# Attention scores made twice, by tokens and by keys, instead of transposed probabilities

### What is the reference?

```python
x = x + _L0_xattn_ref(ctx, ctx, _layernorm(x), ...)        # one head, 120 keys
# L0 ffn: self-attention, projections mixed from 4 experts by a gate per batch
q = moe_proj(Wq, bq).reshape(B, T, H, D)                   # H = 16, D = 8; k, v alike
scores = jnp.einsum('bthd,bshd->bhts', q, k) / np.sqrt(D)
attn = jax.nn.softmax(scores, axis=-1)
out = jnp.einsum('bhts,bshd->bthd', attn, v).reshape(B, T, C) @ Wo + bo
# L1 xattn: the same with keys and values from ctx, and
scores = jnp.where(attn_mask == 0, jnp.float32(-60000.0), scores)
# L1 ffn: 8 experts, top 2, hidden size 256, gelu
```

### What was edited?

The scores are made twice. With the tokens on the partitions they only serve the maximum, which VectorE takes bank by bank (three PSUM banks in rotation) and splits into two bf16 parts, the rounded value and the rest. TensorE transposes the parts, and ScalarE copies them to SBUF. Three steps later TensorE makes the scores with the keys on the partitions (queries masked by head), adds the mask in the cross half, and adds the negated maximum of each head with eight small bf16 matmuls that select the head's two rows. ScalarE makes one exponential of all eight heads from PSUM, already in the orientation that the values need. Scores of unit n and of unit n - 3 are issued interleaved, in different blocks of 32 rows. The masked copies of keys and queries are made by GpSimd; ScalarE makes one plain copy of the keys. The pipeline has 27 steps, and the cross half begins at step 12 instead of 10.

```diff
-LATER = UNITS + 2
-STEPS = LATER + UNITS + 6
+LATER = UNITS + 4
+STEPS = LATER + UNITS + 7
+BANKS = 3
...
-        psS = [ctx.enter_context(nc.psum_tensor(f"psS{i}", [P, 2, 512], F32)) for i in range(2)]
+        psS = [ctx.enter_context(nc.psum_tensor(f"psS{i}", [P, 512], F32)) for i in range(BANKS)]
         psT = ctx.enter_context(nc.psum_tensor("psT", [P, 2, 512], F32))
         psO = ctx.enter_context(nc.psum_tensor("psO", [P, 512], F32))
         psX = ctx.enter_context(nc.psum_tensor("psX", [P, 512], F32))
+        psN = ctx.enter_context(nc.psum_tensor("psN", [P, 512], F32))
...
+            def four_masks(dst, src, nk):
+
+                return nc.gpsimd.tensor_tensor(
+                    dst, src.rearrange("p (o t) -> p o t", o=1).broadcast_to([P, 4, nk]),
+                    rmask[:].rearrange("p (r o) -> p r o", o=1).broadcast_to([P, 4, nk]), ALU.mult)
...
+                    gp.wait_ge(kf_s, at(a, "kf_s", b + 1))
+                    four_masks(km[0][:, b], kf[0][:, b, :], P).then_inc(km_s, 1)
+                    gp.wait_ge(q_s, at(a, "q_s", b + 1))
+                    four_masks(qm[:, b], qg[:, b, :], P).then_inc(qm_s, 1)
...
+            def maximum_turned(g, w, n):
+
+                i = w * UNITS + n
+                rows = slice(64 * (n % 2), 64 * (n % 2) + 64)
+                act.wait_ge(nt_p, at(g, "nt_p", i + 1))
+                nc.scalar.activation(nT[rows, :], psN[rows, 0:P // 2].bitcast(BF16), ACT.Copy).then_inc(nt_s, 1)
...
             def probabilities(g, w, n):
 
                 i = w * UNITS + n
                 nk = (TOK, KEYS)[w]
-
-                if w == 0:
-                    act.wait_ge(nm_s, at(g, "nm_s", i + 1))
-                else:
-                    act.wait_ge(nf_s, at(g, "nf_s", n + 1))
+                act.wait_ge(st_p, at(g, "st_p", i + 1))
                 if i >= 2:
-                    act.wait_ge(pt_p, at(g, "pt_p", i - 1))
-                for r in range(4):
-                    h = n % 2 * HALF + 4 + r
-                    nc.scalar.activation(pr[n % 2][:, 4 + r, 0:nk], psS[n % 2][:, 1, r * nk:(r + 1) * nk],
-                                         ACT.Exp, bias=nm[:, n // 2, h:h + 1])
-                act.wait_ge(sd_s, at(g, "sd_s", i + 1))
-                nc.scalar.activation(pr[n % 2][:, 0:4, 0:nk], sd[n % 2][:, :, 0:nk], ACT.Exp).then_inc(pr_s, 1)
+                    act.wait_ge(pv_p, at(g, "pv_p", i - 1))
+                nc.scalar.activation(pt[n % 2][0:nk], psT[0:nk].rearrange("p a (h t) -> p (a h) t", t=P),
+                                     ACT.Exp).then_inc(pt_s, 1)
...
+                    nc.scalar.activation(kf[0][:, b, :], psT[:, 1, b * P:(b + 1) * P], ACT.Identity,
+                                         bias=bc[:, b, 1:2]).then_inc(kf_s, 1)
...
-            def less_maximum(g, w, n):
-
+            def maximum(g, w, n):
+
+                nk = (TOK, KEYS)[w]
+                for a in range(2):
+                    k = 2 * (w * UNITS + n) + a
+                    h = n % 2 * HALF + 4 * a
+                    dve.wait_ge(s_p, at(g, "s_p", k + 1))
+                    nc.vector.tensor_reduce(
+                        nm[:, n // 2, h:h + 4], score_bank(w, n, a)[:, 0:4 * nk].rearrange("p (h t) -> p h t", h=4),
+                        AX_X, ALU.max, negate=True).then_inc(nm_s, 1)
                 b, half = n // 2, n % 2
                 i = w * UNITS + n
-                nk = (TOK, KEYS)[w]
-                dve.wait_ge(s_p, at(g, "s_p", i + 1))
-                src = psS[n % 2][:, :, 0:4 * nk].rearrange("p a (h t) -> p a h t", h=4)
-                m = nm[:, b, half * HALF:(half + 1) * HALF]
-                nc.vector.tensor_reduce(m.rearrange("p (a h) -> p a h", a=2), src, AX_X, ALU.max,
-                                        negate=True).then_inc(nm_s, 1)
-                dve.wait_ge(nm_s, at(g, "nm_s", i + 1))
-                if w == 1:
-
-                    nc.vector.tensor_scalar(m, m, floor[:, b:b + 1], None, ALU.min).then_inc(nf_s, 1)
-                    dve.wait_ge(nf_s, at(g, "nf_s", n + 1))
-                if i >= 2:
-                    dve.wait_ge(pr_s, at(g, "pr_s", i - 1))
-
-                nc.vector.tensor_tensor(
-                    sd[n % 2][:, :, 0:nk], src[:, 0],
-                    m[:, 0:4].rearrange("p (h o) -> p h o", o=1).broadcast_to([P, 4, nk]),
-                    ALU.add).then_inc(sd_s, 1)
-                if w == 1 and half == 1:
-                    nc.vector.tensor_scalar(ew0[:, b, :], nm[:, b, :], MASKED, None, ALU.add).then_inc(ew_v, 1)
+                m = nm[:, b, half * HALF:(half + 1) * HALF].rearrange("p (a r) -> p a r", a=2)
+                hi, lo = nmp[:, 2 * half:2 * half + 2, 0:4], nmp[:, 2 * half:2 * half + 2, 4:8]
+                dve.wait_ge(nm_s, at(g, "nm_s", 2 * i + 2))
+                if w == 1 and half == 0 and b > 0:
+                    dve.wait_ge(ew_v, at(g, "ew_v", 2 * b))
+                if w == 0:
+                    nc.vector.tensor_copy(hi, m).then_inc(hi_s, 1)
+                else:
+                    nc.vector.tensor_scalar(hi, m, floor[:, b:b + 1], None, ALU.min).then_inc(hi_s, 1)
+                dve.wait_ge(hi_s, at(g, "hi_s", i + 1))
+                if w == 0:
+                    nc.vector.tensor_tensor(lo, m, hi, ALU.subtract).then_inc(lo_s, 1)
+                else:
+                    nc.vector.scalar_tensor_tensor(out=lo, in0=m, scalar=floor[:, b:b + 1], in1=hi, op0=ALU.min,
+                                                   op1=ALU.subtract).then_inc(lo_s, 1)
...
-            def scores(g, which, nk, n):
-
-                b, half = n // 2, n % 2
-                i = which * UNITS + n
-                if half == 0:
-                    if which == 0:
-                        pe.wait_ge(q_s, at(g, "q_s", b + 1))
-                        pe.wait_ge(k_s, at(g, "k_s", 4 * b + 4))
+            def turn_maximum(g, w, n):
+
+                i = w * UNITS + n
+                pe.wait_ge(lo_s, at(g, "lo_s", i + 1))
+                if i == 0:
+                    pe.wait_ge(y_s, at(g, "y_s", GROUP))
+                else:
+                    pe.wait_ge(nt_s, at(g, "nt_s", i))
+                if w == 1 and n in (0, 2):
+                    pe.wait_ge(xcs, at(g, "xcs", 3 + n // 2))
+                if w == 1 and n in (1, 3):
+                    pe.wait_ge(qc_s, at(g, "qc_s", 3 + n // 2))
+                for a in (2 * (n % 2), 2 * (n % 2) + 1):
+                    last = nc.tensor.transpose(psN[32 * a:32 * a + 32, 0:P // 2].bitcast(BF16), nmp[:, a, :], identb[:])
+                last.then_inc(nt_p, 1)
+
+            def products(g, w, n, t):
+
+                nk = (TOK, KEYS)[w]
+                if n is not None:
+                    b, half = n // 2, n % 2
+                    i = w * UNITS + n
+                    if half == 0:
+                        if w == 0:
+                            pe.wait_ge(q_s, at(g, "q_s", b + 1))
+                            pe.wait_ge(km_s, at(g, "km_s", b + 1))
+                        else:
+                            pe.wait_ge(qc_s, at(g, "qc_s", b + 1))
+                            pe.wait_ge(kmc_s, at(g, "kmc_s", b + 1))
+                    if w == 1:
+                        for a in range(2):
+                            pe.wait_ge(nm_s, at(g, "nm_s", 2 * i + a - 2))
+                            mm(score_bank(w, n, a)[:, 0:4 * nk], identb[:], mbig[:, b, :].rearrange(
+                                "p (o k) -> p o k", o=1).broadcast_to([P, 4, nk]), stop=False)
+                if t is not None:
+                    tb, th = t // 2, t % 2
+                    j = w * UNITS + t
+                    if th == 0:
+                        if w == 0:
+                            pe.wait_ge(qm_s, at(g, "qm_s", tb + 1))
+                        else:
+                            pe.wait_ge(qmc_s, at(g, "qmc_s", tb + 1))
+                            pe.wait_ge(mb_s, at(g, "mb_s", 1))
+                    if j == 0:
+                        pe.wait_ge(q_s, at(g, "q_s", GROUP))
+                        pe.wait_ge(kf_s, at(g, "kf_s", GROUP))
                     else:
-                        pe.wait_ge(qc_s, at(g, "qc_s", b + 1))
-                        pe.wait_ge(kc_s, at(g, "kc_s", 4))
-                if i >= 2:
-                    pe.wait_ge(pr_s, at(g, "pr_s", i - 1))
+                        pe.wait_ge(pt_s, at(g, "pt_s", j))
+                    pe.wait_ge(nt_s, at(g, "nt_s", j + 1))
+                    if w == 1:
+                        for a in range(2):
+                            mm(psT[0:nk, a, :], identb[0:nk, 0:nk], mbigT[0:nk, tb, :].rearrange(
+                                "p (o t) -> p o t", o=1).broadcast_to([nk, 4, P]), stop=False)
                 for a in range(2):
-                    out = psS[n % 2][:, a, 0:4 * nk]
-                    if which == 1:
-                        mm(out, identb[:], mbig[:, b, :].rearrange(
```

(119 more changed lines are left out.)

252 lines of the change are left out of this document (129 added, 123 removed).

### What did one profiled run look like?

The page is one execution under the profiler, slowest core; times in us unless marked ns, Lnnn a source line. Parts: engine busy times, 40 slices in busy tenths (PEclk is TensorE's granted clock), DMA queues, the critical chain, the costliest instruction groups (busy, mean ns, idle before and its releaser), DMA issues.

```text
span 2040.4 us, 38599 instructions
## 1 busy us (share of the span) xinstructions
PE 1792.4 (88%) x13060; PEld 1155.5 (57%) x13060; DVE 1392.2 (68%) x3634; ACT 1259.9 (62%) x2944; POOL 196.9 (10%) x382
## 2 busy tenths in 40 slices
PE   3789989899898989889899998989989889898988
PEld 2456566565555656456565655656556565555655
DVE  2577676776767767676776767667667776767664
ACT  1655756667575665757567566665757657575663
POOL 1010010101001010010101101010010100102010
PEclk9899998999989899998999999899999999999998
DMA  3000000000000000000000000000000000000000
GB/s 115 4 1 21 0 0 20 0 20 0 0 20 0 20 0 0 20 0 20 0 20 0 0 20 0 20 0 0 20 0 20 0 20 0 0 20 0 6 1 6
DMA packets 36504, 21.05 MB, mean 10 GB/s; under 512 B 10985, under 2 KB 35713, under 8 KB 36225
## 3 DMA queue, kind: packets, MB, share of 16 engines
q1 hardware_dynamic: 36480, 20.76, 3.8%
HBM read 16.56 MB, written 4.19 MB: 10 GB/s over the span
## 4 chain that ended last, share of the span: by engine, by line
issue 82%; POOL 7%; PE 6%; ACT 1%; DVE 1%; POOLq 1%; SPq 1%; DMA 0%; DVEq 0%; ACTq 0%
PE psS L934 4%; POOL rstd L385 3%; POOL XB L390 3%; POOL ve L383 1%; PE psT L1094 1%; SPq L325 0%; PE psO L934 0%; DMA mo_b<-in_mo_b 0%; POOL ve L373 0%; ACT km L588 0%; PE psT L934 0%; PE psX L934 0%; ACT pr L539 0%; DVE nm L775 0%; POOLq L384 0%
## 5 line engine op out<-in xcount | busy, mean ns | idle before, releaser
L775 DVE TENSOR_REDUCE nm<-psS 128x8 f32<-128x1024 f32 (+1 forms) x256 | 303.9, 1187 | 125.3 <-PE psS L934 125.3
L470 ACT ACTIVATE pt<-psT 128x1024 f32<-128x1024 f32 (+1 forms) x256 | 263.4, 1029 | 162.2 <-PE psT L1094 160.8
L934 PE MATMUL psS<-km,qg 32*128 32x480 f32 (+1 forms) x1024 | 307.2, 680 | 39.8 <-ACT pr L542 34.5
L539 ACT ACTIVATE pr<-psS,nm 128x120 f32<-128x120 f32 (+1 forms) x1024 | 289.7, 378 | 69.0 <-DVE nm L780 65.5
L1094 PEld LDWEIGHTS psT<-ident,pr 128*120 128x120 f32 (+1 forms) x2048 | 249.2, 150 | 122.1 <-issue 107.1
L934 PEld LDWEIGHTS psS<-mo_w,hsc 128*128 128x128 f32 x2048 | 264.4, 191 | 78.2 <-issue 68.9
L1094 PE MATMUL psT<-ident,pr 128*120 128x128 f32 (+1 forms) x2048 | 303.8, 297 | 4.2 <-ACT pt L470 4.2
L934 PE MATMUL psS<-XD,mo_w 128*128 128x512 f32 x512 | 285.4, 653 | 16.9 <-ACT hid L441 14.8
L441 ACT ACTIVATE hid<-psS,mo_b 128x512 f32<-128x512 f32 x256 | 174.3, 687 | 190.2 <-PE psS L934 189.8
L934 PE MATMUL psS<-mo_w,hsc 128*128 128x128 f32 x2048 | 268.8, 276 | 0.0
L830 DVE TENSOR_TENSOR hsc<-psS,hid 128x512 f32<-128x512 f32 x256 | 174.8, 688 | 119.2 <-PE psS L934 116.3
(11 more groups left out here) (174 smaller groups left out, 2372.5 us busy)
## 6 DMA issues: line engine op xcount, KB each, us to landing
X<-in_x SPq DMA_DIRECT2D x16, 256.0 KB, 3.6
out_x<-X SPq DMA_DIRECT2D x16, 256.0 KB, 2.3
ctx_in<-in_ctx SPq DMA_DIRECT2D x16, 240.0 KB, 3.3
msk_in<-in_mask SPq DMA_DIRECT2D x16, 240.0 KB, 3.4
mo_w<-in_mo_w SPq DMA_DIRECT2D x2, 1024.0 KB
ff_w<-in_ff_w SPq DMA_DIRECT2D x1, 768.0 KB
sel<-in_sel SPq DMA_DIRECT2D x1, 512.0 KB
xa_w<-in_xa_w SPq DMA_DIRECT2D x1, 256.0 KB
```

Of the source, the lines that this page charges most:

```text
L470: nc.scalar.activation(pt[n % 2][0:nk], psT[0:nk].rearrange("p a (h t) -> p (a h) t", t=P), ACT.Copy).then_inc(pt_s, 1)
L539: nc.scalar.activation(pr[n % 2][:, 4 + r, 0:nk], psS[n % 2][:, 1, r * nk:(r + 1) * nk], ACT.Exp, bias=nm[:, n // 2, h:h + 1])
L775: nc.vector.tensor_reduce(m.rearrange("p (a h) -> p a h", a=2), src, AX_X, ALU.max, negate=True).then_inc(nm_s, 1)
L934: return nc.tensor.matmul(out, lhsT, rhs, start=start, stop=stop, **kw)
```

### What were the times without the change?

| | before |
|---|---|
| median of three runs | 2038.87 us |
| profiled execution, its own time | 2042.25 us |
| its span | 2040.4 us |
| PE busy | 1792.4 us (88%) |
| PE weight loads busy | 1155.5 us (57%) |
| VectorE (DVE) busy | 1392.2 us (68%) |
| ScalarE (ACT) busy | 1259.9 us (62%) |
| GpSimd (POOL) busy | 196.9 us (10%) |
| mean granted TensorE clock | 0.944 of full |

### What was expected?

The prediction took attention to be bound by TensorE, with ScalarE close behind. TensorE's +6 us less 3 us for pipeline filling gave +3 us a group, 48 us in all: 2085 us, range 1995 to 2190.

### Did it help?

The kernel now needs 23.3% more time.

The changed kernel takes 2510.72 us (median of four runs, 2505.06 to 2520.79), against 2037.17 us for the kernel before beside it: a ratio of 1.2332, 95% interval 1.2285 to 1.2378. The predicted 2085 us and its whole range, 1995 to 2190 us, missed it by far: the kernel got 473 us slower, ten times what was forecast.

What follows compares the result with a forecast made beforehand.

Steps and rivals of the forecast that it cites:

- TensorE's added work: TensorE in attention, per group: products, masks, selecting matmuls and turned maxima take 46.4 us in place of 40.1, +6 us.
- shorter filling of the pipeline: ScalarE loses five other operations and 16 masked key copies, which shortens the pipeline's filling by an estimated 3 us a group.
- count of the products: Attention score products: both kinds stand together in 5 steps of each half, so 22 slots in place of 16, 1.15 us each.
- four row blocks run at once: Scores by keys and by tokens, issued in four different row blocks, all run together in about 1.15 us.
- The selections: Eight selecting matmuls per unit on TensorE, at an estimated 0.6 us a unit, 9.6 us a group.
- one closed loop: Products, exponential and next products over one buffer: 3.1 us a step, 3.7 in the cross half, no shorter than before.
- row blocks that don't run at once: Slower case for the score products: the ten shared slots double, ending near 2260 us; no separate chance given.

### Why was the prediction wrong?

- **The cause of the outcome is the clock that TensorE was granted, a term the prediction's sum did not have.** The sum was TensorE's added work, +6 us a group (one of 16 passes of the loop), less 3 us for a shorter filling of the pipeline: 2085 us, where 2510.72 were measured. It priced every matmul at its duration at full clock. The mean granted clock fell from 0.944 to 0.810. Split in windows of 1 us, the lower clock adds 434.8 us to the span where it added 104.5, and the work of TensorE counted at full clock is nearly the same, 1701.6 against 1688.0 us. That is 330 of the 466 us by which the spans differ (304 by an estimate that takes work at half clock to last 1.85 times as long and not twice, since the same three pieces of a step took 3.45 us at half clock and 1.86 at full). Two score products that take 1.13 us at full clock take 2.08 us at half clock, and over a third of the changed span is at half clock (953 of 2506 us; before, 229 of 2040).

- **What costs the clock is thin work (32 rows of the array or fewer) in place of full-array work, and this was shown on the kernel before.** There, the eight 128-row transposes of a unit (one batch, 8 heads) were replaced by matmuls of 32 rows that take no longer at full clock (1.06 against 1.09 us), with every step, wait and copy left: clock 0.804, 2288.73 us, ratio 1.1239 (1.1191 to 1.1287). TensorE was busy in 20.00 of 20.00 us of a stretch at clock 0.50, so a busy engine is not enough. That it is the rows, and not that transposes were replaced by matmuls, shows in three runs that differ in rows alone: in the changed kernel, twelve added matmuls per unit gave 2498 and 2779 us with 128 and 64 rows, at clock 0.883 and 0.772, and 2844 to 2865 us with 32 rows, at 0.737 to 0.742. The change takes just those full-array transposes away and puts 32-row products and 8-row selections there. No run gave the changed kernel its clock back without adding work, so how much of the 330 us is thin work and how much the new waits below is not shown.

- What the Trainium skill says on this, in "TensorE: Matmul & The Clock Gate", Part 1, is that the clock gate goes by how busy the engine has recently been. By that rule alone the thin matmuls, with no more idling (243.8 against 248.0 us), would have cost nothing; these runs don't agree, with 20.00 us busy at granted clock 0.50, and the measurement decides. The beginning of the stretches fits it better: in the kernel before, in the changed one and in the one with replaced transposes, each stretch at half clock comes within a few microseconds after at least 0.9 us of idling, though as much idling often stands without such a stretch behind it.

- **Where in a group it is lost.** In the steady self-attention steps both kinds of scores stand together, and the clock stays at 0.99 for 10 us. It is 0.50 over 20 us in which the self half drains, and 0.53 over 20 us in which the cross half fills and then runs its first steps with both kinds; it is also low in the first steps of a group. But the draining cross half, with one kind alone, runs at 1.00. The kernel before was at half clock in 28 stretches of 8.2 us in the mean, the changed one in 68 of 14.0. The prediction's count of the products (22 slots for the two halves, of which 12 hold one kind) had these steps in view, as work only.

- **That four row blocks run at once was right.** The four products take 1.24 us against a forecast 1.15; two took 1.13. The Trainium skill, "TensorE: Matmul & The Clock Gate", section "Architectural detail: the array is 16× 32×32, not 1× 128×128", says that the array is built of 16 sub-arrays of 32x32, and that one of them can run a matmul while others still load weights. The trace agrees, with these numbers. The full-clock self step lasts 2.87 us (forecast 3.1, before 3.02), and the cross step 1374.98 - 1371.15 = 3.83 us (forecast 3.7):

```profile
1371.15 0.67 PE L971 MATMUL psS<-km,qg 32*128 32x480 f32 x1
...
1374.98 0.67 PE L971 MATMUL psS<-km,qg 32*128 32x480 f32 x1
```

- **The added work, forecast at 6 us a group, was 0.9** (13.6/16; 2.5 by the estimate with the factor 1.85). The selections take 0.50 us and start 0.27 us before the products end, so they add 0.23, not 0.6; this term was oversized.

- **The shorter filling of the pipeline, forecast at 3 us a group, did not come.** From the first scores of a group to the first exponential of the turned form, the changed kernel needs 1305.66 - 1294.16 = 11.5 us; the kernel before needed 1069.48 - 1061.95 = 7.5 us to the first copy. One more step lies between, and in the changed kernel these steps run at half clock, as the window of its first 16 us shows. Kernel before, then changed:

```profile
1061.95 1.13 PE L934 MATMUL psS<-km,qg 32*128 32x512 f32 x4
...
1069.48 1.02 ACT L470 ACTIVATE pt<-psT 128x1024 f32<-128x1024 f32 x1 [1.53 <-PE psT L1094]
```

```profile
1294.16 1.13 PE L971 MATMUL psS<-km,qg 32*128 32x512 f32 x4
...
1305.66 1.02 ACT L583 ACTIVATE pt<-psT 128x1024 f32<-128x1024 f32 x1 [2.78 <-PE psT L971]
```

```profile
1295.33:1311.33 16.00, 13.12 (x68) 6.03 (x72) 8.20 (x20) 3.02 (x6) 2.53 (x3) 0.57 0.24 66
```

- **Waits: 122 us, 7.6 a group, where the prediction's sum had nothing.** TensorE idles 370.0 us in place of 248.0. The waits of TensorE over the whole span of the changed kernel (waiting line, what it waits for, us in total, times, longest):

```profile
PE psT L971 <- ACT pt L583: 73.3, 64, 1.4
...
PE psS L971 <- DVE hsc L870: 23.8, 30, 1.2
...
PE psS L971 <- DVE nm L811: 19.0, 37, 1.1
PE psS L971 <- ACT nT L550: 17.7, 15, 1.2
PE psN L1111 <- DVE nmp L829: 15.5, 16, 1.0
...
PE psS L971 <- ACT pt L583: 8.9, 15, 0.8
```

and the kernel before:

```profile
PE psS L934 <- ACT pr L542: 34.5, 16, 6.1
...
PE psT L1094 <- ACT pt L470: 4.2, 16, 0.3
```

  The prediction named one closed loop, products, exponential and next products over one buffer, and priced it as no longer than the old step. The old step also waited for the exponentials (pr) and the copies (pt), 38.7 us; the loop now costs 73.3 + 8.9 = 82.2 us, 43.5 more. As much comes from a chain that the prediction left out, the maxima on their way through VectorE (nm, nmp) and ScalarE (nT), 52.2 us, and 23.8 us stand in the front stage, where the experts wait for VectorE (hsc). These shares were read from the traces alone, no run took one of them away.

- The way in which the prediction let the time go further up, row blocks that don't run at once, with 2260 us, was not what happened.

- **Open:** the rule by which the chip grants the clock. Spreading the selections over 64 rows with zero weights lowered the clock from 0.810 to 0.788 and made the kernel slower (2678 us); its longer loop is seen in the trace, its lower clock isn't explained. Whether the changed kernel would keep its clock with the new waits taken away was not tried either.

### What carries over to other kernels?

Before replacing full-array work (a transpose too) by matmuls on blocks of 32 rows or fewer, look at the granted clock of the stretch, and price the new work at both levels: here nearly equal work at full clock cost 16% of the old span (330 of 2040 us) through the clock. Look at the waits of TensorE too, since the stretches at half clock began behind idle time of about a microsecond or more. Running several row blocks together is no safeguard: in the group looked at the steady self-attention steps kept the clock, but the first cross steps with both kinds stayed at half clock. Padding with full-array matmuls raised the clock and hardly paid: with 202 us of it the ratio stayed within overlapping intervals (1.2261 against 1.2332), and 93 us, placed where the clock was low, made the kernel 26 us faster.

### What did the runs show of the hardware that was not expected?

- A granted clock of 0.50 (1.2 GHz) held for 20 us in which TensorE never idled and spent 11.8 us on matmuls of 32 rows.
- Matmuls with 32 rows put between others lowered the mean clock, from 0.801 to 0.810 in four executions to 0.727 to 0.742; the same with 128 rows raised it to 0.878 to 0.883.
- The kernel before, with eight 128-row transposes a unit, ran at 1.00 in the two windows of 16 us in the middle of its attention, and at 0.944 in the mean; with 32-row matmuls in their place the mean was 0.804.
- Each of the 28 stretches at half clock in the kernel before, and of the 68 in the changed one, came within a few microseconds after at least 0.9 us of idling of TensorE; what differed most between kernels with extra matmuls of 128 and 32 rows was how long the stretches lasted, 6.5 against 17.9 us in the mean.
- Four float32 products in four row blocks take 1.24 us and two 1.13, where one on the full array takes two instructions of 0.56 us busy time each (285.4/512). The selections on 64 rows did not run beside the 32-row products (0.62 us behind them); those on 8 rows did in part (0.50 us, 0.27 of it beside them).
